# Reordering the second layer: batch 1's norm directly behind batch 0's scans, shared tiles and ten state sums ahead of the first sorted tile

**Profiler page.** How to read it: one execution, slowest core, us unless ns; L and a number is a source line. 1 busy time by engine, 2 the same in 40 slices (tenths; PEclk the granted TensorE clock), 3 DMA queues, 4 the chain that set the end, 5 groups by cost and what they waited for, 6 DMA issues and landing times. The chain is left out here.

```text
span 1134.7 us, 31020 instructions
## 1 busy us (share of the span) xinstructions
PE 927.1 (82%) x11628; PEld 850.5 (75%) x11628; DVE 768.8 (68%) x1496; ACT 771.9 (68%) x1276; POOL 539.6 (48%) x481
## 2 busy tenths in 40 slices
PE   3889999999999999999999536999959458899940
PEld 2788888888889888888899435888839348889840
DVE  6699988998899889988999542423329656520202
ACT  4789998898889888988897423433345165668831
POOL 5366765665656556655663244203218260023423
PEclk8899999999999999999999857999979678989975
DMA  8200000000000000000000313122101012013211
GB/s 276 79 3 21 2 2 21 2 2 20 2 21 2 2 20 2 2 21 2 21 2 3 142 53 96 37 64 60 38 14 31 5 36 59 16 42 98 64 51 43
DMA packets 42253, 41.89 MB, mean 37 GB/s; under 512 B 5504, under 2 KB 37248, under 8 KB 41728
## 3 DMA queue, kind: packets, MB, share of 16 engines
q1 hardware_dynamic: 38016, 31.51, 9.0%
q0 software_dynamic: 4096, 8.40, 2.6%
HBM read 25.60 MB, written 14.29 MB: 35 GB/s over the span
## 5 line engine op out<-in xcount | busy, mean ns | idle before, releaser
L645 DVE TENSOR_TENSOR Pl<-Pr 128x1024 f16<-128x1024 f32 x256 | 325.2, 1292 | 45.9 <-ACT Pr L548 44.3
L548 ACT ACTIVATE Pr<-SC,cur_nesc,cur_esc 128x1024 f32<-128x1024 f32 x256 | 308.8, 1210 | 28.5 <-issue 10.4
L409 PE MATMUL SC<-QK 128*128 128x256 f16 x1024 | 238.8, 274 | 1.0 <-ACT QK L530 1.0
L410 PE MATMUL SC<-QK 128*128 128x256 f16 x1024 | 238.9, 274 | 0.0
L435 PE MATMUL OP<-V,Pr 128*128 128x129 f16 x2048 | 212.0, 220 | 9.3 <-DVE osum L666 9.3
L437 PE MATMUL OP<-V,Pl 128*128 128x65 f16 x2048 | 205.4, 192 | 0.0
L435 PEld LDWEIGHTS OP<-V,Pr 128*128 128x128 bf16 x2048 | 183.9, 97 | 16.4 <-issue 13.6
L757 POOL TENSOR_TENSOR Ob<-osum,rden 128x128 f32<-128x128 f32 x128 | 133.4, 1042 | 109.7 <-DVE osum L666 109.0
L437 PEld LDWEIGHTS OP<-V,Pl 128*128 128x128 f16 x2048 | 181.0, 97 | 2.7
L1647 POOL DMA_INDIRECT yg<-ys,slots x64 | 75.9, 1186 | 146.4 <-DMA ys<-yb 61.9
L1163 PE MATMUL DB<-wd,hid 128*128 (+1 forms) x864 | 128.2, 293 | 4.6 <-ACT hid L1282 3.2
(11 more groups left out here) (189 smaller groups left out, 2117.6 us busy)
## 6 DMA issues: line engine op xcount, KB each, us to landing
ys<-yb SPq DMA_DIRECT2D x92, 64.0 KB, 1.5
xg<-xs SPq DMA_DIRECT2D x12, 384.0 KB, 4.2
wst<-in_up SPq DMA_DIRECT2D x8, 512.0 KB, 3.7
xs<-zero SPq DMA_DIRECT2D x2, 1472.0 KB, 14.3
scratch<-in_up SPq DMA_DIRECT2D x1, 2304.0 KB, 8.3
wd<-in_wd SPq DMA_DIRECT2D x1, 2304.0 KB, 13.4
wd<-in_wd SPq DMA_DIRECT2D x1, 2048.0 KB
QK<-in_wqkv SPq DMA_DIRECT2D x4, 384.0 KB, 7.0
```

Source lines behind the costliest of these rows:

```text
L409: eng.matmul(out, QK[:, b, 1, key:key + P], rhs, start=True, stop=False)
L410: mm = eng.matmul(out, QK[:, b, 2, key:key + P], rhs, start=False, stop=True)
L548: eng.activation(Pr[:, n % PB, :, :], SC[s % 2][:, :, :], ACT.Exp, bias=cur_nesc[:, b:b + 1], scale=cur_esc[:, b:b + 1]).then_inc(s_exps, 1)
L645: eng.tensor_tensor(Pl[:, n % PB, :, :].rearrange("p a b -> p (a b)"), pr, high(pr)[:, 1::2], ALU.subtract).then_inc(s_low_probs, 1)
```

**Starting point.**

| | before |
|---|---|
| median of 3 runs | 1141.48 us (1137.24 to 1141.56) |
| the profiled execution: time, span | 1136.56 us, 1134.7 us |
| TensorE products busy | 927.1 us (82%) |
| VectorE busy | 768.8 us (68%) |
| ScalarE busy | 771.9 us (68%) |
| GpSimd busy | 539.6 us (48%) |
| 840 to 870 us: TensorE, VectorE, ScalarE busy of 30 | 23.05, 22.46, 18.41 |
| 900 to 930 us: the same | 19.96, 14.21, 16.53 |
| 930 to 960 us: the same | 19.20, 19.16, 16.73 |
| 960 to 990 us: the same | 28.80, 20.73, 18.69 |

**Task.**

```python
x = _layernorm(x + _L0_attn_ref(x, ...))
x = _layernorm(x + _L0_ffn_ref(x, ...))      # its norm is norm 1
x = _layernorm(x + _L1_attn_ref(x, ...))     # its norm is norm 2
x = _layernorm(x + _L1_ffn_ref(x, ...))

# _L1_attn_ref, x of (2, 1024, 128), 16 states per channel
xf = _depthwise_conv(x, conv_w, conv_b)
dt = jax.nn.sigmoid(xf @ dt_w.T + dt_b) * (DT_MAX - DT_MIN) + DT_MIN
A = -jax.nn.softplus(a_log)
def step(s, inp):
    xt, dtt = inp
    expA = jnp.exp(dtt[..., None] * A)
    s = expA * s + (dtt * xt)[..., None] * b
    y = jnp.einsum('bcd,cd->bc', s, c)
    return (s, y)

# _L1_ffn_ref
probs = jax.nn.softmax(flat @ router_w.T)
topk_p, topk_i = jax.lax.top_k(probs, TOP_K)           # weights: topk_p over their sum
for e in range(E):
    out = out + _mlp(flat, w_fc[e], w_proj[e]) * combine[:, e:e + 1]
out = out + _mlp(flat, shared_fc, shared_proj)         # _mlp: relu squared between two products
```

**Change tried.** Norm 1 of batch 0 is turned one unit earlier on TensorE (TURN_1), its rows on ScalarE two units before that, its statistics in two halves behind the combines; the step product of batch 0 follows the whole loop of the first layer. Behind batch 0's scans VectorE combines batch 1 in two halves, with batch 0's shifts of norm 2 between them; batch 1's rows and turn of norm 1 stand ahead of batch 0's split, ranks and placement. The eight shared tiles of batch 0 get a loop of their own, with step product 1 behind unit 49, and ten state sums of batch 1 (AHEAD) stand on TensorE, and their decays on ScalarE, in front of the first sorted tile of unit 54; the other six follow units 54 to 56. Norm 2 of batch 1 is turned behind unit 59 instead of 62, and its scatter is paced two units earlier.

```diff
--- before.py
+++ after.py
@@ -840,18 +840,16 @@
 UNITS = SPARSE_3 + TILES
 
 
-TURN_1 = SHARED_0 - 1
-STEP_1 = SHARED_0 + 4
-TURN_2 = SPARSE_2 + 8
-
-
-STATES = (0, 2, 4, 7, 10, 12, 14, 16)
+TURN_1 = SHARED_0 - 2
+STEP_1 = SHARED_0 + 3
+AHEAD = 10
+TURN_2 = SPARSE_2 + 5
 
 
 def states_behind(u):
 
-    k = u - SPARSE_2 + 1
-    return range(STATES[k], STATES[k + 1]) if 0 <= k < len(STATES) - 1 else ()
+    n = AHEAD + 2 * (u - SPARSE_2)
+    return range(n, n + 2) if AHEAD <= n < DS else ()
 
 
 def sorted_tile(u):
@@ -1202,23 +1200,32 @@
                     down_products(u - LAG2)
                 if u == TURN_1:
                     turn(1, 0)
-                if u == TURN_1 + 1:
-                    step_products(0)
+            step_products(0)
             for n in range(DS):
                 state_products(0, n)
             turn(2, 0)
             logits(2)
+            turn(1, 1)
             ranks(2)
-            turn(1, 1)
-            for u in range(SHARED_0, UNITS + LAG2):
-                if u + 1 < UNITS and sorted_tile(u + 1):
-                    sorted_turn(u + 1)
-                if u < UNITS:
+            for u in range(SHARED_0, SPARSE_2 + LAG2):
+                if u < SPARSE_2:
                     up_products(u)
                 if u >= SHARED_0 + LAG2:
                     down_products(u - LAG2)
                 if u == STEP_1:
                     step_products(1)
+                if u >= SPARSE_2 - 3:
+                    state_products(1, u - SPARSE_2 + 3)
+            for n in range(LAG2 + 3, AHEAD):
+                state_products(1, n)
+            sorted_turn(SPARSE_2)
+            for u in range(SPARSE_2, UNITS + LAG2):
+                if u + 1 < UNITS and sorted_tile(u + 1):
+                    sorted_turn(u + 1)
+                if u < UNITS:
+                    up_products(u)
+                if u >= SPARSE_2 + LAG2:
+                    down_products(u - LAG2)
                 for n in states_behind(u):
                     state_products(1, n)
                 if u == TURN_2:
@@ -1322,30 +1329,35 @@
                     down_read(u - LAG2)
                 if u < E + 1:
                     w1_high(u)
+                if u == TURN_1 - 2:
+                    rows(1, 0)
                 if u == TURN_1:
-                    rows(1, 0)
-                if u == TURN_1 + 1:
                     read(1, 0)
             sigmoids(0)
             for n in range(DS):
                 decays(0, n)
             rows(2, 0)
             read(2, 0)
+            rows(1, 1)
+            read(1, 1)
             split_high(2)
             weights(2)
-            rows(1, 1)
-            read(1, 1)
-            for u in range(SHARED_0, UNITS + LAG2):
+            for u in range(SHARED_0, SPARSE_2):
+                activate(u)
+                if u == STEP_1:
+                    sigmoids(1)
+                    for n in range(NEA):
+                        decays(1, n)
+            for n in range(NEA, NEA + AHEAD):
+                decays(1, n)
+            sorted_read(SPARSE_2)
+            for u in range(SPARSE_2, UNITS + LAG2):
                 if u + 1 < UNITS and sorted_tile(u + 1):
                     sorted_read(u + 1)
                 if u < UNITS:
                     activate(u)
-                if u >= SHARED_0 + LAG2 and sorted_tile(u - LAG2):
+                if u >= SPARSE_2 + LAG2 and sorted_tile(u - LAG2):
                     down_read(u - LAG2)
-                if u == STEP_1:
-                    sigmoids(1)
-                    for n in range(NEA):
-                        decays(1, n)
                 for n in states_behind(u):
                     if n + NEA < DS:
                         decays(1, n + NEA)
@@ -1566,10 +1578,11 @@
                     diagonal(2 * (u - E - 1) + 1)
                 if u == 33:
                     combine(0, 0)
+                    statistics(1, 0, (0,))
+                if u == 40:
+                    combine(0, 1)
+                    statistics(1, 0, (1,))
                 if u == 41:
-                    combine(0, 1)
-                    statistics(1, 0)
-                if u == 43:
                     shifts(1, 0)
             convolve(0)
             step_inputs(0)
@@ -1577,22 +1590,25 @@
                 scan(0, n)
             add_states(0)
             statistics(2, 0)
-            finish(1)
+            combine(1, 0)
+            statistics(1, 1, (0,))
             shifts(2, 0)
+            combine(1, 1)
+            statistics(1, 1, (1,))
             choose(2)
+            shifts(1, 1)
+            low(0)
             split_low(2)
             probabilities(2)
             place(2)
-            shifts(1, 1)
-            low(0)
             convolve(1)
-            for k in range(4):
-                add_shared(SHARED_0 + k)
+            add_shared(SHARED_0)
+            add_shared(SHARED_0 + 1)
             step_inputs(1)
             for n in range(DS):
                 scan(1, n)
-                if n in (0, 1, 3, 6):
-                    add_shared(SHARED_0 + 4 + (0, 1, 3, 6).index(n))
+                if n < TB - 2:
+                    add_shared(SHARED_0 + 2 + n)
             add_states(1)
             statistics(2, 1)
             shifts(2, 1)
@@ -1660,7 +1676,7 @@
             inverse_deviations(1, 1)
             scatter(2)
             inverse_deviations(2, 1)
-            scatter(3, 66)
+            scatter(3, 64)
             gather(2, SPARSE_3 + 1)
             inverse_deviations(3, 0)
             gather(3)
```

**Effect.** The edit saved 1.6% of the run time.

The changed kernel takes 1121.37 us (median of 4 runs, 1120.23 to 1124.56) against 1141.48 us (now the median of 4): ratio 0.9837, 95% interval 0.9807 to 0.9868, so 20.1 us faster by the medians. The two profiled executions differ by less, 1136.56 against 1121.68 us, and their spans by 14.8 us (1134.7 against 1119.9). In the later comparison, of the experiments, the kernel before had a median of 1136.94 us over 13 runs (1134.64 to 1139.41); the changed kernel was not run there again. Some 15 us are therefore what the traces can show of the change; the other 5 us lie in how high the few runs of the kernel before came out at first.

The account below looks back on a forecast made before the run. Bound: VectorE's batch 0 scans and batch 1's routing, then TensorE from the second layer's first sorted tile. 7.5 - 17.9 - 2.0, some 12 us less, gave 1129 us, range 1121 to 1139.

Parts of the forecast that it names:

- the earlier norm brings batch 0's scans forward: Batch 0's norm 1 moves ahead of the last tiles; step product at 833.4 instead of 839.16, scans 5.7 us earlier.
- the second norm's shifts come 3.3 us earlier: VectorE, batch 0's norm 2: shifts no longer stand behind the second combine (2.18) and its statistics, 3.3 us in all.
- the longer way to the split gives back: Batch 0's split waits for batch 1's rows, turn and read on ScalarE: some 6.5 us back, scatter at about 909.4.
- the loads would let the first sorted tile go near 938: Second layer: scatter from about 909.4 would let the first sorted tile go near 938, but no longer releases it.
- the first sorted tile would then wait for the tenth scan: TensorE, second layer: scans from near 921.5, tenth ends near 946, tile turns at about 948, 7.5 us later than 940.80.
- The stretch behind it: TensorE after the first sorted tile: ten sums leave, 17.9 us, with two down products of about 1 us each.
- The way in which it could have ended slower: Batch 1's scans start near 943, first sorted tile at 970, 29 us lost exceed 20 won: 1151 us; slower 0.09.

**Why the prediction was right in direction and short in size.**

The main cause: TensorE, which bounds the rest of the kernel, waited 11.2 us for the load of the first sorted tile while sums and shared products that needed nothing of that load stood behind it. The change puts them in front. From the first sorted tile's turn on TensorE to ScalarE's first activation of unit 64, which lies behind every moved sum, it then takes 39.6 us instead of 61.5, and that tile turns only 6.0 us later (946.83 against 940.80), because the earlier norms start batch 1's scans at 917.52 instead of 929.47: without them, with the same sums in front, the tile turned at 960.54. The activation of unit 64 comes 15.9 us earlier by this. With the earlier norms alone the kernel took 1128.5 us, with the sums ahead alone 1134.81, with both and six sums instead of ten 1121.4, against 1136.94 before in the same comparison.

The forecast was 1129 us, 12.4 less than 1141.48, by 7.5 us lost at the first sorted tile and 19.9 won behind it. Measured were 1121.37 us, at the lower end of the forecast range. The mechanism held; of the 7.6 us by which the time is lower than forecast, 2.4 are terms that were mis-sized (14.8 us off the span instead of 12.4), and the other 5 lie in the runs of the kernel before. Point by point:

- That the earlier norm brings batch 0's scans forward was right, its size short: 5.7 us forecast, 8.0 measured (840.75 against 848.77). The step product starts at 835.55, later than the 833.4 forecast, but takes 1.83 us instead of 3.78. Before, TensorE had mostly waited ahead of it (3.44 of 8 us busy from 830 to 838, granted clock 0.79, and 0.57 from 838 to 846, where the product ran); now it worked on into it (6.26 of 8 us from 830 to 838, clock 1.00). The forecast didn't count that the same product runs near 2.4 instead of 1.2 GHz.
- That the second norm's shifts come 3.3 us earlier behind the halved combine was right (7.1 us instead of 10.4 from the adding of the states to the shifts), and so was what the longer way to the split gives back: 6.2 us measured (12.85 instead of 6.68 from the choice to the scatter), 6.5 forecast. That the loads would let the first sorted tile go near 938 came out by luck: where only six sums stand in front, it went at 938.01 upon its load, but the scatter there started 3.4 us earlier than forecast (905.98 against 909.4) and took 27.3 us instead of 24.3.
- That the first sorted tile would then wait for the tenth scan and not for the scatter was right, and the step was a little mis-sized: 7.5 us later forecast, 6.0 measured. Two misses cancel in it. The scans started 4 us earlier than forecast, at 917.52 instead of 921.5, but the tenth ended at 944.9, only 1 us earlier than forecast: between the first ones VectorE waited for the shared down products and for ScalarE's decays, so that ten scans of 2.3 us took 27.4 us.
- The stretch behind it was mis-sized: 19.9 us forecast, 21.9 measured. The ten sums, at 3.57 us a pair, are 17.9 us of it. The forecast counted two down products; by the order of the program before, the up products of unit 53 and a third down product had stood behind the first turn as well. So the trace's sum is 6.0 - 21.9 = -15.9 at unit 64, where -12.4 had been put down, and -14.8 at the end of the span.
- The remaining 5 us of the 20.1 between the medians are no step of the kernel. The profiled execution of the kernel before took 1136.56 us, 4.9 below its own median, and 13 later runs had a median of 1136.94. What makes single executions of the same kernel differ by that much, no trace here shows.
- The way in which it could have ended slower, scans so late that the first sorted tile loses more than the sums win, is close to what the kernel with the sums ahead but the norms as before did: scans from 929.47, the tile at 960.54, and 2.1 us left of the gain. Without the earlier norms the rest of the change is worth nearly nothing. Of these norms batch 0's is the larger half: with the sums in front, it alone brings unit 64 forward by 10.9 us, batch 1's order adds 4.1.

**What to carry to other kernels.**

Where the engine that bounds the rest waits for a load, look on its own queue for work behind the wait that doesn't need the load, and put in front as much as is ready in that time and no more: here six sums did as well as ten (spans of 1119.4 and 1119.9 us). Such a move shifts the bound to whatever makes the moved work ready, so its price has to be read on that chain: the earlier norms alone gave 6.8 us at the activation of unit 64 (part of it from a shorter scatter, see below), the moved sums alone 0.9, both 15.9. The Trainium skill, in Perfetto Trace Analysis, "Optimization Strategy", says to find the gaps of the contended engine and the semaphore that ends them, and to make that dependency start sooner or finish faster; the trace agrees, with 11.2 us behind one load, and here the remedy was also to give the engine other work meanwhile.

**What the runs showed of the hardware that was not expected.**

GpSimd's indirect transfers take about twice as long to issue while VectorE scans. From the timelines of the changed kernel, GpSimd's scatter beside VectorE's first scans of batch 1:

```profile
915.50 0.96 POOL L1647 DMA_INDIRECT xs<-split,slots  x1 [0.31 <-issue]
...
918.55 2.03 POOL L1647 DMA_INDIRECT xs<-split,slots  x1 [0.30 <-issue]
920.89 2.07 POOL L1647 DMA_INDIRECT xs<-split,slots  x1 [0.30 <-issue]
...
917.52 2.29 DVE L1557 TENSOR_TENSOR_SCAN st<-scratch 128x1024 f32<-128x1024 f32 x1
919.91 2.29 DVE L1557 TENSOR_TENSOR_SCAN st<-scratch 128x1024 f32<-128x1024 f32 x1
922.29 2.29 DVE L1557 TENSOR_TENSOR_SCAN st<-scratch 128x1024 f32<-128x1024 f32 x1
```

An issue of 0.96 us becomes one of 2.03 to 2.07 when it starts during a scan, while the scans keep their 2.29; one that started just ahead of a scan (931.17 against 931.29) still took 0.96. It doesn't run at half speed, as far as the ends tell: the two issues shown end 0.77 and 0.76 us after the scan in which they started (920.58 against 919.81, 922.96 against 922.20), and the other three of this scatter that started in a scan end 0.76 to 0.77 us after it. With six sums in front instead of ten, five more do the same (920.81 against 920.04, for one). So an issue stands until the scan is over, and what it costs depends on how much of the scan is left. The scatter took 27.7 us here, 24.3 before, and 21.1 with the earlier norms alone, where no scan ran beside it; that is 3.2 us of what that kernel gained. The Trainium skill, in GPSIMD Engine Reference, "1. Specifications", says that GpSimd's SBUF interfaces are shared with VectorE and contend with VectorE instructions that have two SBUF inputs. The scan has two (the decays and the step inputs), and the 0.96 against 2.03 us agree.

In the kernel with the earlier norms alone (the sums in their old place) something else stays open. VectorE's addition of a shared tile started 9.1 us after the down product that it needs had ended (920.5 us), about when the scatter did, at 928.6, and TensorE stood behind it. From the timelines of that kernel, VectorE's and TensorE's:

```profile
929.58 0.29 DVE L1482 TENSOR_TENSOR x<-x,DB 128x128 f32<-128x128 f32 x1 [12.42 <-remote]
...
930.01 2.05 PE L1163 MATMUL DB<-wd,hid 128*128 128x128 f32 x8 [8.87 <-issue]
```

ScalarE's activation of unit 52 likewise started at 931.09, after 5.72 us of idle time, for up products whose records on TensorE end at 921.1. The profile names no engine of this core that released them, and what did stays open. The first sorted tile wasn't held up by it, as it then still waited 1.11 us for the load; but batch 1's scans, which stand behind that addition, started only when the scatter was done, and so didn't slow it.
